# Sorted expert phases: one GpSimd copy for both weight matrices, four up banks, down products two tiles behind

**Profiler page.** One profiled execution on the slowest core, in us unless ns is written; L12 is line 12 of the kernel. 1 busy time (PEld: TensorE's weight loads), 2 busy tenths in 40 slices (PEclk: granted clock), 3 DMA queues, 4 the chain that ended last, 5 costly groups with the idle time before them and its releaser, 6 DMA issues. The chain is left out here.

```text
span 1180.9 us, 27279 instructions
## 1 busy us (share of the span) xinstructions
PE 919.8 (78%) x9844; PEld 671.4 (57%) x9850; DVE 749.7 (63%) x1772; ACT 593.8 (50%) x984; POOL 414.4 (35%) x631
## 2 busy tenths in 40 slices
PE   4489997945699998912798889869999999971680
PEld 2356555833577768911477677546566565541680
DVE  4589983636788854414555654678999999852340
ACT  1168885413377763310234354438888888860220
POOL 1356620351577704564010000034443344203325
PEclk9589998966799998965899999979999999995795
DMA  9100000323000002313100000000000000000112
GB/s 355 50 15 15 11 2 25 96 63 129 13 25 21 21 5 74 87 52 136 63 0 1 1 0 0 1 1 2 2 2 2 2 2 2 2 1 25 59 56 72
DMA packets 39048, 43.96 MB, mean 37 GB/s; under 512 B 5152, under 2 KB 35616, under 8 KB 38432
## 3 DMA queue, kind: packets, MB, share of 16 engines
q1 hardware_dynamic: 21744, 28.17, 6.8%
q0 software_dynamic: 4096, 8.40, 2.3%
q10 hardware_dynamic: 13104, 5.97, 1.7%
HBM read 28.76 MB, written 13.76 MB: 36 GB/s over the span
## 5 line engine op out<-in xcount | busy, mean ns | idle before, releaser
L904 ACT ACTIVATE work<-ring 128x1024 f32<-128x1024 f32 (+1 forms) x256 | 249.3, 974 | 72.4 <-PE ring L641 50.6
L800 DVE TENSOR_REDUCE mrow<-ring 128x4 f32<-128x1024 f32 x192 | 233.5, 1218 | 33.0 <-PE ring L604 32.9
L674 PE MATMUL bank<-work,Vaug 128*32 128x256 f32 (+1 forms) x2048 | 132.3, 371 | 1.6 <-DVE work L821 1.2
L510 POOL CAST Z<-work 128x512 bf16<-128x512 f32 (+1 forms) x122 | 82.0, 672 | 112.5 <-DVE work L476 86.6
L297 PE MATMUL bank<-maskb,identb 128*128 128x512 bf16 x127 | 36.8, 448 | 83.3 <-DVEq L304 80.7
L586 PE MATMUL ring<-identb,Z 128*128 128x128 bf16 x1024 | 74.3, 231 | 12.7 <-DVE Z L507 12.6
L893 ACT ACTIVATE work<-bank 128x512 bf16<-128x512 bf16 x128 | 76.5, 597 | 11.7 <-PE bank L628 11.6
L674 PEld LDWEIGHTS bank<-work,Vaug 128*32 128x32 f32 x2048 | 64.0, 109 | 31.7 <-issue 3.8
L586 PEld LDWEIGHTS ring<-identb,Z 128*128 128x128 bf16 x1024 | 63.4, 104 | 24.8 <-DVE Z L507 13.8
L297 PEld LDWEIGHTS bank<-maskb,identb 128*128 128x128 bf16 x132 | 13.9, 111 | 105.0 <-POOLq L287 80.1
L513 POOL MEMSET Z<- 128x64 bf16 x29 | 4.5, 156 | 179.5 <-PE bank L628 179.5
(11 more groups left out here) (333 smaller groups left out, 2187.6 us busy)
## 6 DMA issues: line engine op xcount, KB each, us to landing
work<-sorted_in SPq DMA_DIRECT2D x91, 64.0 KB, 1.9
sorted_out<-work ACTq DMA_DIRECT2D x91, 64.0 KB, 1.6
region_b<-in_pack SPq DMA_DIRECT2D x1, 4747.5 KB, 14.2
region_a<-in_pack SPq DMA_DIRECT2D x1, 4242.0 KB, 13.4
region_a<-in_pack SPq DMA_DIRECT2D x1, 3598.0 KB, 14.2
region_b<-in_pack SPq DMA_DIRECT2D x1, 3332.5 KB, 22.4
sorted_in<-z SPq DMA_DIRECT2D x2, 1024.0 KB, 18.4
out<-x SPq DMA_DIRECT2D x1, 1024.0 KB, 6.8
```

Of the source, the lines that this page charges most:

```text
L510: return g.tensor_copy(dst, src.unsqueeze(2).to_broadcast([P, R, count, HD]))
L674: ins = nc.tensor.matmul(bank6[32 * j:32 * j + 32, g * SEQ + from_q:(g + 1) * SEQ], Vaug[:, b % 2, t, 32 * head:32 * head + 32], PT[:, PT_ ...
L800: g.tensor_reduce(mrow[:, p, :], ring[:, s:s + 2, :].rearrange("p h (t n) -> p (h t) n", t=2), AX_X, ALU.max).then_inc(red_done, 1)
L904: g.activation(PT[:, PT_SLOT[p], :].rearrange("p (h n) -> p h n", h=2)[:, :, 0:width], ring[:, s:s + 2, 0:width], ACT.Exp, scale=SC).then_ ...
```

**Old kernel.**

- median of 3 runs: 1183.78 us (1182.88 to 1184.36)
- the profiled execution: 1182.74 us, its span 1180.9 us
- first sorted phase, first up product to the end of the last down product: about 197.7 to 238.4 us of the span
- last sorted phase, the same: about 1102 to 1148 us
- TensorE busy: 919.8 us (78% of the span)
- VectorE busy: 749.7 us (63%)
- ScalarE busy: 593.8 us (50%)
- GpSimd busy: 414.4 us (35%)

**Reference program.**

```python
# layer 0: 14 experts, hidden 256; x is 2048 x 128
logits = x @ router_w
assignments = jnp.argmax(logits, axis=-1)
hid = jnp.einsum('nd,edf->nef', x, w1) + b1
hid = jax.nn.gelu(hid, approximate=False)
all_out = jnp.einsum('nef,efd->ned', hid, w2) + b2
sel = jnp.take_along_axis(all_out, assignments[:, None, None], axis=1)[:, 0, :]
moe_out = sel * weights[:, None]                # weights: softmax probability of the chosen expert
...
# layer 3: 8 experts, hidden 512
logits = xf @ gate_w + gate_b
one_hot = jax.nn.one_hot(jnp.argmax(logits, axis=-1), E, dtype=xf.dtype)
h = jax.nn.gelu(jnp.einsum('td,edh->teh', xf, w1), approximate=True)
y = jnp.einsum('teh,ehd->ted', h, w2)
out = jnp.einsum('te,ted->td', one_hot, y)
```

**Modification.** In the first and the last sorted phase both matrices of an expert (and in the first its bias columns) now lie side by side in the pack, and GpSimd copies them in one instruction, 514 columns in the first phase and 1024 in the last, into one of four buffers. The copy for tile j waits for the down products of tile j-4. VectorE's copy of the second matrix is gone. The up products use four banks, the down products follow two tiles behind in two further banks, and VectorE moves results out three tiles behind. ScalarE stores a result four tiles behind. The wait of the up products for the activation is gone, because the down products that stand before them on TensorE have already waited for it. In routing, one pair of small VectorE instructions that computed the column of the second matrix is gone. The second phase is written with the same functions, with unchanged work.

```diff
-        SORTED = [dict(widths=(L0F + L0F // P, L0F)), dict(widths=(3 * L1F,)), dict(widths=(L3F, L3F))]
+        SORTED = [dict(width=2 * L0F + L0F // P, down=L0F + L0F // P), dict(width=3 * L1F, down=2 * L1F),
+                  dict(width=2 * L3F, down=L3F)]
...
-            widths = SORTED[m]["widths"]
-            for which, width in enumerate(widths):
-                step(g.tensor_scalar(sort[:, 4 + which, 0:J], tile_e[:, 0:J], float(width), None, ALU.mult))
-                ins = g.tensor_copy(tile_col[:, which, 0:J], sort[:, 4 + which, 0:J])
-            ins.then_inc(tiles_ready, 1)
+            step(g.tensor_scalar(sort[:, 4, 0:J], tile_e[:, 0:J], float(SORTED[m]["width"]), None, ALU.mult))
+            g.tensor_copy(tile_col[:, 0:J], sort[:, 4, 0:J]).then_inc(tiles_ready, 1)
...
+        def sorted_buffers(m):
+            take = carve()
+            J, f, W = sorted_tiles(m), MOE[m]["f"], SORTED[m]["width"]
+            slots = lambda n, w: take(n * w).rearrange("p (r n) -> p r n", r=n)
+            return dict(y=slots(J, P), rows=slots(4, P), rowsT=slots(2, P), h=slots(4, f * P), w=slots(4, W),
+                        g=slots(2, f * P) if m == 1 else None)
...
-            def up(j, s):
-                pe.wait_ge(w1_ready, first + j + 1)
+            def up(j, slot):
+                pe.wait_ge(w_ready, first + j + 1)
                 pe.wait_ge(rows_evac, first + j + 2)
-                earlier(pe, tile_h, m, j)
-                for fc in range(f):
-                    ins = nc.tensor.matmul(ring[:, s, fc * P:(fc + 1) * P], w1t[:, s, fc * P:(fc + 1) * P],
-                                           sorted_rowsT[:, s, :], start=True, stop=True)
+                for fc in range(ups):
+                    ins = nc.tensor.matmul(ring[:, slot, fc * P:(fc + 1) * P], B["w"][:, slot, fc * P:(fc + 1) * P],
+                                           B["rowsT"][:, slot % 2, :], start=True, stop=True)
                 ins.then_inc(tile_up, 1)

-            def down(j, s):
+            def down(j, slot):
                 pe.wait_ge(tile_h, first + j + 2)
-                pe.wait_ge(w2_ready, tile_no(m, 0) - (sorted_tiles(1) if m == 2 else 0) + j + 1)
                 earlier(pe, tile_y, m, j)
                 for fc in range(f):
-                    ins = nc.tensor.matmul(ring[:, 2 + s, 0:P], sorted_h[:, s, fc * P:(fc + 1) * P],
-                                           w2t[:, s, fc * P:(fc + 1) * P], start=(fc == 0), stop=(fc == f - 1))
+                    at = down_at + fc * P
+                    ins = nc.tensor.matmul(ring[:, 4 + slot % 2, 0:P], B["h"][:, slot, fc * P:(fc + 1) * P],
+                                           B["w"][:, slot, at:at + P], start=(fc == 0), stop=(fc == f - 1))
                 ins.then_inc(tile_down, 1)

             def step(j, slot, turn):
                 if not (isinstance(j, int) and j == J - 1):
                     T(j + 1, (slot + 1) % 4, turn + (slot + 1) // 4)
-                up(j, slot % 2)
-                if not (isinstance(j, int) and j == 0):
-                    down(j - 1, (slot + 1) % 2)
...
+                up(j, slot)
                 if not (isinstance(j, int) and j < 2):
-                    gated_down(j - 2, (slot + 2) % 4)
+                    down(j - 2, (slot + 2) % 4)
...
             def step(j, slot, turn):
-                s = slot % 2
                 if not (isinstance(j, int) and j == J - 1):
-                    rows_out_of_bank(j + 1, 1 - s)
-                at = dve.value_load(tile_col[0:1, 1, bass.ds(j, 1)], min_val=0, max_val=(M["n"] - 1) * W)
-                earlier(dve, tile_down, m, j)
-                g.tensor_copy(w2t[:, s, 0:W], col(M["region"], M["plan"], "w2")[:, bass.ds(at, W)]).then_inc(w2_ready, 1)
-                if not (isinstance(j, int) and j == 0):
-                    y_out_of_bank(j - 1, 1 - s)
+                    rows_out_of_bank(j + 1, (slot + 1) % 2)
+                if m == 1:
+                    gated(j, slot)
+                elif not (isinstance(j, int) and j < 3):
+                    y_out_of_bank(j - 3, (slot + 1) % 4)
...
-            def step(j, slot, turn):
-                s = slot % 2
+            def hidden(j, slot):
                 act.wait_ge(tile_up, first + j + 2)
-                earlier(act, tile_down, m, j)
+                if m or not (isinstance(j, int) and j < 4):
+                    act.wait_ge(tile_down, first + j - 2)
...
+            def step(j, slot, turn):
+                hidden(j, slot)
+                if not (isinstance(j, int) and j < 4):
+                    store(j - 4)
...
-                over_tiles(act, m, step, lead=2)
-                store(J - 2)
-                store(J - 1)
+                over_tiles(act, m, step, lead=4)
+                for j in range(J - 4, J):
+                    store(j)
...
             for j in range(J):
-                at = pool.value_load(tile_col[0:1, 0, j:j + 1], min_val=0, max_val=(M["n"] - 1) * W)
-                if m == 1:
-                    if j > 3:
-                        pool.wait_ge(tile_down, first + j - 2)
-                    nc.gpsimd.tensor_copy(w12t[:, j % 4, :], w1[:, bass.ds(at, W)]).then_inc(w1_ready, 1)
-                else:
-                    earlier(pool, tile_h, m, j)
-                    nc.gpsimd.tensor_copy(w1t[:, j % 2, 0:W], w1[:, bass.ds(at, W)]).then_inc(w1_ready, 1)
+                at = pool.value_load(tile_col[0:1, j:j + 1], min_val=0, max_val=(M["n"] - 1) * W)
+                if j > 3:
+                    pool.wait_ge(tile_down, first + j - 2)
+                nc.gpsimd.tensor_copy(TILE[m]["w"][:, j % 4, :], weights[:, bass.ds(at, W)]).then_inc(w_ready, 1)
```

More of the change, by code:

```diff
@@ L1177, in bias_dve @@
             c["act_out"] += 1
[L1180 to L1190, removed]
+        def sorted_buffers(m):
[4 more added lines that the diff above has]
+                        g=slots(2, f * P) if m == 1 else None)
+        TILE = [sorted_buffers(m) for m in range(3)]
         rows_back = xT.rearrange("p (t n) -> p t n", n=P)
@@ L1228, in load @@
             def load(j, slot):
-                sp.dma_start(sorted_rows[:, slot, :], sorted_in[bass.ds(j * P, P), :]).then_inc(rows_in[slot], 16)
+                sp.dma_start(TILE[m]["rows"][:, slot, :], sorted_in[bass.ds(j * P, P), :]).then_inc(rows_in[slot], 16)
             sp.wait_ge(phase_end, 4 * PHASES.index(("sorted", m)))
@@ L1246, in sorted_pe @@
         def sorted_pe(pe, m):
-            M = MOE[m]
-            J, f, first = sorted_tiles(m), M["f"], tile_no(m, 0)
+            B, f, first, down_at = TILE[m], MOE[m]["f"], tile_no(m, 0), SORTED[m]["down"]
+            J = sorted_tiles(m)
+            ups = 2 * f if m == 1 else f
             def T(j, slot, turn):
@@ L1276, in step @@
                     T(j + 1, (slot + 1) % 4, turn + (slot + 1) // 4)
-                up(j, slot % 2)
-                if not (isinstance(j, int) and j == 0):
-                    down(j - 1, (slot + 1) % 2)
[L1281 to L1300, removed]
+                up(j, slot)
                 if not (isinstance(j, int) and j < 2):
-                    gated_down(j - 2, (slot + 2) % 4)
+                    down(j - 2, (slot + 2) % 4)
             T(0, 0, 0)
-            if m == 1:
-                over_tiles(pe, m, gated_step, lead=2)
-                for j in (J - 2, J - 1):
-                    gated_down(j, j % 4)
-            else:
-                over_tiles(pe, m, step)
-                down(J - 1, (J - 1) % 2)
+            over_tiles(pe, m, step, lead=2)
+            for j in (J - 2, J - 1):
+                down(j, j % 4)
         def sorted_dve(dve, own, c, m):
-            M = MOE[m]
-            J, first, W = sorted_tiles(m), tile_no(m, 0), SORTED[m]["widths"][-1]
+            B, J, first = TILE[m], sorted_tiles(m), tile_no(m, 0)
             g = nc.vector
@@ L1320, in rows_out_of_bank, with y_out_of_bank @@
                 earlier(dve, tile_up, m, j)
+                rowsT, bank = B["rowsT"][:, s, :], TBANK[s][:, 0:P]
                 if m == 0:
-                    ins = g.tensor_copy(sorted_rowsT[:, s, :], TBANK[s][:, 0:P])
+                    ins = g.tensor_copy(rowsT, bank)
                 elif m == 1:
-                    ins = g.tensor_scalar(sorted_rowsT[:, s, :], TBANK[s][:, 0:P], col(region_b, PACK1, "scale"), None,
-                                          ALU.mult)
-                else:
-                    ins = g.tensor_scalar(sorted_rowsT[:, s, :], TBANK[s][:, 0:P], col(region_b, PACK3, "ln2w"),
-                                          col(region_b, PACK3, "ln2b"), ALU.mult, ALU.add)
+                    ins = g.tensor_scalar(rowsT, bank, col(region_b, PACK1, "scale"), None, ALU.mult)
+                else:
+                    ins = g.tensor_scalar(rowsT, bank, col(region_b, PACK3, "ln2w"), col(region_b, PACK3, "ln2b"),
+                                          ALU.mult, ALU.add)
                 ins.then_inc(rows_evac, 1)
-            def y_out_of_bank(j, s):
```

(63 more changed lines are left out.)

16 lines of the change are left out of this document (6 added, 10 removed).

**Outcome.** Change in run time: -0.67%.

The kernel after takes 1173.95 us (median of 6 runs, 1173.20 to 1176.38) against 1182.99 us (6 runs, 1178.11 to 1184.36) before: ratio 0.9933, 95% interval 0.9913 to 0.9952. The profiled execution took 1174.41 us with a span of 1172.6 us, 8.3 us less than the span of before.

The account below looks back on a forecast made before the run. TensorE was taken to pace all three sorted phases, the first also held by a loop of releases. 5.0 + 0.8 - 1.0 gave about 5 us less: 1178.8 us, within 1176.8 to 1181.2.

Parts of the forecast that it names:

- a loop of releases through ScalarE: First sorted phase: up products and GpSimd's weight copy wait for the activation, so a tile takes 1.27 us, not 1.0.
- 1.05 to 1.1 us a tile: First sorted phase: with both waits out of the loop, about 25 tiles at full clock give 25 x 0.2 = 5.0 us.
- Up to 0.8 us at the start: Start of the first sorted phase: three more tiles go up during the table load, giving back up to 0.8 us.
- stores four tiles behind cost 0.5 us in each phase: Before the gathers of each phase: lagging stores queue up behind the last activation, costing about 0.5 us each.
- the last phase gains near nothing: Last sorted phase: TensorE is busy 38.00 of 38.00 us, GpSimd's copy stays under a tile's 1.9 us; gain near nothing.
- The rival: First phase: GpSimd's wide copies and VectorE's copies block each other, tile stays 1.27 us, later stores cost 1 us+; 1185 us.

**Why the prediction was wrong: direction right, cause and size not.**

The prediction was 1178.8 us (1176.8 to 1181.2), about 5 us faster. The kernel after took 1173.95 us, ratio 0.9933 (0.9913 to 0.9952), 6 to 10 us faster.

**The main cause of the gain is a register read that left VectorE's queue.** For its copy of the second matrix VectorE had to read the tile's column from memory into a register, in every tile of the first sorted phase: a load of 307 ns (median) and register operations around it. By them the copy of the matrix began mostly 0.7 to 0.9 us after the copy ahead of it; without the read it is 0.2 us. One round of its queue came to 1.2 to 1.3 us, and to 1.55 us or more in every fourth tile, where its loop turns over, while TensorE needs 1.0 us a tile. With the change's banks, buffers and lag, but the second matrix still copied by VectorE, the kernel gained nothing (1182.8 us against 1182.63 before). With the register read taken out of that kernel (it then always copied the same expert's matrix), it took 1173.93 us against 1181.8 us before, the full gain. With the read alone put into the changed kernel, its value unused, it took 1178.04 us, and a tile 1.16 us instead of 1.01. That the same read was the limit in the old schedule too follows from the same rounds in its trace; there the copy and the read were only taken out together.

**That a loop of releases through ScalarE makes a tile 1.27 us instead of 1.0: this step failed.** The prediction took GpSimd's 27.9 us of waiting for the activation, and the up products' wait for it, as the limit, and the four banks and the lag of two tiles as the cure. With exactly that schedule, but the second matrix still copied by VectorE, the kernel took 1182.8 us, ratio 0.9996 (0.9984 to 1.0008): no gain. With the single GpSimd copy, its four buffers and the old schedule of two banks and one tile of lag it took 1176.41 us, ratio 0.9942 (0.9924 to 0.9959), and a tile 1.07 us. GpSimd's wait was that of an engine with time over. The trace of before had the signs of it, groups and the queue's own line first, then two lines of VectorE's timeline:

```profile
L1270 PE MATMUL ring<-work 128*128 128x128 f32 x116 | 20.4, 301 | 3.2 <-issue 2.1 <-ACT work L1397 1.0
L1261 PE MATMUL ring<-work 128*128 128x128 f32 x116 | 20.2, 301 | 0.0
...
L1341 DVE COPY work<-region_a 128x256 f32 x29 | 10.0, 346 | 14.4 <-PE ring L1270 10.3 <-issue 4.1
```

```profile
L1339 DVEq TENSOR_LOAD <-tile_col x29: 301/307/562, 197.9 to 236.6; - x29
```

```profile
215.52 0.27 DVE L1322 COPY work<-bank 128x128 f32<-128x128 f32 x1
216.24 0.29 DVE L1341 COPY work<-region_a 128x256 f32 x1 [0.44 <-PE ring L1270]
```

TensorE never stood still ahead of the up products (L1261), which by the prediction waited for the activation; it did ahead of the down products (L1270), and 1.0 of those 3.2 us is the table load. VectorE's matrix copy (L1341) began 0.72 us after the copy ahead of it, and the queue's line lists 29 loads of 307 ns. Most of the idle time ahead of the copy, 10.3 us, is put down to TensorE's down products and only 4.1 us to "issue", so it looked like a wait for TensorE. The prediction counted VectorE's copy by its busy time and left out what the queue does ahead of it, which the busy column doesn't hold.

**1.05 to 1.1 us a tile, and so 25 x 0.2 = 5.0 us: too small.** TensorE is back to back: 142 matmuls in 16 us, 1.01 us a tile. For some 24 tiles at full clock that is 24 x (1.27 - 1.01) = 6.2 us. The direction of this term came out, but not by its mechanism.

**Up to 0.8 us at the start: too small.** The first 8 us of the phase held 28 matmuls before and 44 after, 16 more, which is 1.8 tiles and so about 1.8 us. Only part is the wait of 1.01 us itself. The rest is the clock: in the second 4 us the granted clock was 0.50 before and 0.77 after, that is, TensorE left its lower level of 1.2 GHz sooner when it no longer stood still behind the table load. Here the schedule does pay: the three kernels with two banks and the late load show 0.50, 0.50 and 0.60 in that stretch, the four with four banks 0.77 to 1.00, each in one trace. In the kernel before, loading the table ahead of the phase gave 0.69 and a ratio of 0.9984 (0.9973 to 0.9995), 0.6 to 3.2 us for one added instruction; the times alone leave open whether that is more than the wait of 1.01 us. The Trainium skill (TensorE: Matmul & The Clock Gate, "What's actually happening") has the same two levels, set by how busy TensorE has been; the traces agree with the levels.

**That stores four tiles behind cost 0.5 us in each phase: wrong.** From the last result moved out of its bank to the first gather it is 2.1 us in the first phase before (238.43 to 240.56) and 2.2 us after (229.48 to 231.66), and in the last phase 2.15 us in both. The stores that had lagged were issued while the last down products ran.

**That the last phase gains near nothing: right.** 38 us hold 343 matmuls in both kernels. Changed alone it gave a ratio of 0.9993 (0.9980 to 1.0007), and its sorted phase took 48.8 to 49.8 us in the changed kernels and 49.5 before. A copy of 1024 columns took 1043 ns, under the 1.9 us of a tile.

**The rival, that both engines' copies hold each other up and the tile stays at 1.27 us, did not come.** GpSimd's copy of 514 columns takes 618 ns. In the kernel whose two engines both copy and VectorE reads no register, they average 403 and 342 ns, and TensorE never waits. The collision was in the kernel before: VectorE's copy took 0.52 us instead of 0.29 where GpSimd's had begun 0.03 us ahead of it. The prediction looked for it only on the side of the changed kernel; taking VectorE's copy away ended it, which is worth an estimate of up to 1.5 us (64 ns more on average, 359 against 295 ns in another kernel of the same schedule, over 24 tiles) and wasn't isolated.

In sum, the first phase became 7.7 us shorter in the traces: about 6 from the tiles at full clock, about 2 from the start, nothing lost at the end. Of these, 5.4 us came with the copy's move alone (38.5 us instead of 43.9); the schedule on top of it gave 2.3 (36.2). Each of these is one trace, and two traces of the old schedule differ by 1.2 us (43.9 and 42.7); the ratios, 0.9942 and 0.9933, don't tell the schedule's part from nothing. The remaining 0.6 us between the spans are the sum of stretches whose differences go both ways (-1.2, +1.6, -0.5, -0.5 us). What sets them was not isolated, so that 1.2 of the 8.3 us, ahead of the phase, can't be credited to the change by what these runs show.

**What to carry to other kernels.**

Before naming the engine that bounds a loop, add up its whole queue for one round, register reads, register operations and waits with the copies, not the busy time alone: here an engine that was 61% busy (18.23 of 30 us) was the limit. "Issue" ahead of an instruction with a run-time address is a hint of it and no proof: in the last phase it stood for 9.9 us ahead of the same copy and cost nothing, as TensorE was busy throughout. Give the run-time address to one engine that has time, and let one register serve both copies. To see which of two waits binds, change one at a time: here the wait with the larger total, 27.9 us, was worth 0.06 us of a tile (1.07 against 1.01), and moving VectorE's copy away, with its register read and its collisions with GpSimd's, was worth the other 0.20.

**What the runs showed that was not expected.**

The same register read costs GpSimd nothing that shows in the kernel after: its first four copies of 514 columns took 2.63 us together, 0.66 us apiece, where one alone is 0.62 us, though each has its own load (286 ns) and register operations (152 and 18 ns). But GpSimd is not spared it. Its first two copies in the kernel before, of 258 columns:

```profile
195.65 0.40 POOL L1454 COPY work<-region_a 128x258 f32 x1 [34.05 <-DVEq L287]
196.32 0.40 POOL L1454 COPY work<-region_a 128x258 f32 x1 [0.27 <-issue]
```

They too start 0.67 us apart, with 0.27 us idle. So a read spaces two copies on GpSimd by about 0.66 us, whatever their length: a copy of 618 ns fills nearly all of that, one of 0.40 us leaves 0.27 idle. On VectorE, where a copy takes 0.28 us, the spacing was mostly 0.7 to 0.9 us. One read for one long copy on GpSimd was therefore nearly free. What makes up the spacing beyond the recorded load and register operations, and what the turn of VectorE's loop adds in every fourth tile, was not isolated.

The clock at the start of a phase went with small stops: with a stop of 1.01 us behind a table load its mean in the second 4 us of the phase was 0.50, the lower level of 1.2 GHz, in two kernels and 0.60 in a third; in the five without the stop it was 0.69 to 1.00.
